# A hyperbolic projection mixed one batch ahead, with three buffers and folded attention vectors

## The chip, the cores and the metric

The kernel runs on one core of a Trainium2 chip. The metric is the device time of one execution in microseconds. TensorE multiplies, VectorE and ScalarE work element by element, GpSimd computes and issues indirect transfers, SyncE issues the other transfers. The engines run their own instruction lists and meet only at semaphores.

## The reference

A graph network of two layers on 12500 nodes of 256 features and 200000 edges: graph attention, token attention, a hyperbolic graph layer, a mixture of experts. The part that matters here is the end of the second step and the node-wise part of the third:

```python
x = x + out_x @ W_out + b_out                # token attention, L0_ffn
u = layernorm(x)                             # eps 1e-5
h_raw = u @ W.T + b                          # L1_gnn
h_dir = h_raw / max(norm(h_raw), 1e-12)
h_mag = sigmoid(u @ mag_w.T + mag_b) * 1.5
h = h_dir * h_mag
scores = h[src] @ attn_w[:256] + h[tgt] @ attn_w[256:]
```

The kernel needs per node the row `h`, its dot product with the first half of `attn_w` (kept beside the row in `b_table`) and that with the second half (kept in `dst_score`).

## The kernel before

The nodes are 98 tiles of 128 rows, taken as NB = 14 batches of T = 7 tiles. The program is a sequence of stages; `hyp_project` is the one after the token attention and ahead of the second edge stage. Each stage ends before the next begins.

Per batch `hyp_project` does the following. SyncE loads x (896 KB) and the slice weights `swt` (1792 KB) into one of two buffers (`load`). GpSimd adds `b_out` to all of x (L1551). TensorE mixes (`mix`, L1645): per tile four 128x128 blocks of `swt` times `w_comb`, into banks 4 to 7 in turn. VectorE adds the bank to x (`update`, L1572), which frees the bank, then makes the statistics (L169, L174), and after ScalarE's root (L188) the reciprocal and the shift (L180, L182). ScalarE normalises (L195). TensorE transposes (L208, banks 0 and 1), ScalarE copies back (L199), and TensorE projects (`project`, L1658, banks 2 and 3). VectorE adds the bias to give `raw` (L1592), copies the magnitude column (L1593) and makes both attention dots (L1587). ScalarE squares `raw` with a sum (L1623) and then takes the exponential and the square root of the norm (L1626, L1627), each with its table load. VectorE turns these into one factor per row (L1599 to L1605), scales the rows (L1608) and the dots (L1610, L1611), and SyncE stores x and the rows (`store`).

Order is set by hand, by each engine's list and its semaphore waits. TensorE's list is project(b), mix(b+1), project(b+1), mix(b+2). Tile i of a mix waits until the update has freed the bank of tile i-4 (L1643). VectorE's list is, for each b: update(b), statistics, scale, shift, results of b. Two batches make one turn of a loop on every engine (`Fori`). The helper class `Front` holds the loading, statistics, normalising and transposing that other stages use as well.

Of the kernel before, what the change touches and what calls it, by code (L numbers as in the profile page):

```python
# [1466 lines left out]
def hyp_project(nc, c, w, w_comb):  # L1467


    with ExitStack() as ctx:  # L1470
# [3 lines left out]
        def sem(name):  # L1474
# [9 lines left out]
        att = sb("att", [P, 2, D])  # L1484
        mag_b = sb("mag_b", [P, 1])
        raw = sb("raw", [P, T, D])
        z = sb("z", [P, T])
        junk = sb("junk", [P, 2, 2, D])
# [5 lines left out]
        dots = sb("dots", [P, 2, T])  # L1494
        act_junk = sb("act_junk", [P, D])
        swt_loaded = [sem("swt_loaded0"), sem("swt_loaded1")]
        x_stored = [sem("x_stored0"), sem("x_stored1")]
        rows_stored = [sem("rows_stored0"), sem("rows_stored1")]
        (w_loaded, mixed, x_mixed, w_turned, w_ready, projected, raw_made, squared, norm_made, ez_made, dv, scored, bias_added) = (sem(s) for s in (
            "w_loaded", "mixed", "x_mixed", "w_turned", "w_ready", "projected", "raw_made", "squared", "norm_made", "ez_made", "dv", "scored", "bias_added"))  # L1500
        dotted, x_biased, passed_sp = sem("dotted"), sem("x_biased"), sem("passed_sp")
        V = 5
        with nc.Block() as block:
            @block.sync
            def _(sp):
                sp.dma_start(b_out[:, :], spread_row(w["L0_ffn_b_out"], D)).then_inc(w_loaded, 16)
                sp.dma_start(b_row[:, :], spread_row(w["L1_gnn_b"], D)).then_inc(w_loaded, 16)
                sp.dma_start(att[:, :, :].rearrange("p a d -> p (a d)"), spread_row(w["L1_gnn_attn_w"].rearrange("o d -> (o d)"), 2 * D)).then_inc(w_loaded, 16)
                sp.dma_start(mag_b[:, :], spread_row(w["L1_gnn_mag_b"], 1)).then_inc(w_loaded, 16)
                sp.dma_start(wg[:, :, :], w["L1_gnn_W"].rearrange("(c p) n -> p c n", p=P)).then_inc(w_loaded, 16)  # L1510
                sp.dma_start(w_ext[:, :, D:], w["L1_gnn_mag_w"].rearrange("one (c p) -> p c one", p=P), allow_slow_non_contiguous=True).then_inc(w_loaded, 16)
                for p in range(2):
                    sp.sem_inc(rows_stored[p], 16)

                def load(b, p):
                    f.load(sp, nc, c.x1, b, p)
                    nc.sync.dma_start(swt[:, p, :, :], c.swt.rearrange("n p k -> p n k")[:, bass.ds(b * T, T), :]).then_inc(swt_loaded[p], 16)

                def store(b, pair, p):
                    sp.wait_ge(x_mixed, 1 + (b + 1) * T)  # L1520
                    sp.sem_inc(passed_sp, 1)
                    nc.sync.dma_start(tiles_of(c.x2, b), f.x[:, p, :, :]).then_inc(x_stored[p], 16)
                    sp.wait_ge(scored, b + 1)
                    sp.sem_inc(passed_sp, 1)
                    nc.sync.dma_start(tiles_of(c.b_table, b), rows[:, p, :, :]).then_inc(rows_stored[p], 16)

                for p in range(2):
                    load(p, p)
                with sp.Fori(0, NB // 2 - 1) as pair:
                    for p in range(2):  # L1530
                        b = pair * 2 + p
                        store(b, pair, p)
                        sp.wait_ge(x_stored[p], 16 * pair + 16)
                        sp.sem_inc(passed_sp, 1)
                        sp.wait_ge(projected, 1 + (b + 1) * T)
                        sp.sem_inc(passed_sp, 1)
                        load(b + 2, p)
                for p in range(2):
                    store(NB - 2 + p, None, p)
                for p in range(2):  # L1540
                    sp.wait_ge(x_stored[p], 16 * (NB // 2))
                    sp.wait_ge(rows_stored[p], 16 + 16 * (NB // 2))

            @block.gpsimd
            def _(pool):
                pool.wait_ge(w_loaded, 96)
                with batches(pool) as pair:
                    for p in range(2):
                        pool.wait_ge(f.loaded[p], 16 * pair + 16)
                        pool.sem_inc(passed_sp, 1)  # L1550
                        op = nc.gpsimd.tensor_tensor(f.x[:, p, :, :], f.x[:, p, :, :], b_out[:, :].rearrange("p (o d) -> p o d", o=1).broadcast_to([P, T, D]), ALU.add)  # L1551
                        op.then_inc(x_biased, 1)

            @block.vector
            def _(dve):
                prime(dve, x_mixed, raw_made, dotted)
                v = nc.vector
                v.memset(dots[:, :, :], 0.0)
                v.memset(rows[:, :, :, :], 1.0)
                dve.wait_ge(w_loaded, 96)  # L1560
                dve.wait_ge(w_turned, 1)
                op = v.tensor_copy(w_ext[:, :, 0:D], c.bank[4][:, :].rearrange("p (c n) -> p c n", c=2))
                op.then_inc(w_ready, 1)
                with batches(dve) as pair:
                    for p in range(2):
                        b = pair * 2 + p

                        def update():
                            dve.wait_ge(x_biased, b + 1)
                            for i in range(T):  # L1570
                                dve.wait_ge(mixed, b * T + i + 1)
                                v.tensor_tensor(f.x[:, p, i, :], f.x[:, p, i, :], c.bank[4 + i % 4][:, 0:D], ALU.add).then_inc(x_mixed, 1)  # L1572
                            dve.wait_ge(x_mixed, 1 + (b + 1) * T)

                        f.vector(dve, nc, b, pair, p, update)

                        def chain(op, n):

                            op.then_inc(dv, 1)
                            dve.wait_ge(dv, b * V + n)  # L1580
# [9 lines left out]
                        for i in range(T):  # L1590
                            dve.wait_ge(projected, 1 + b * T + i + 1)
                            v.tensor_tensor(raw[:, i, :], c.bank[2 + i % 2][:, 0:D], b_row[:, :], ALU.add)  # L1592
                            v.tensor_copy(z[:, i:i + 1], c.bank[2 + i % 2][:, D:D + 1]).then_inc(raw_made, 1)  # L1593
                            if i:
                                dot(i - 1)
                        dot(T - 1)
                        v.tensor_scalar(z[:, :], z[:, :], mag_b[:, 0:1], None, ALU.add).then_inc(bias_added, 1)
                        dve.wait_ge(norm_made, b + 1)
                        chain(v.tensor_scalar(norm[:, :], norm[:, :], 1e-12, None, ALU.max), 1)  # L1599

                        dve.wait_ge(ez_made, b + 1)
                        chain(v.tensor_scalar(ez[:, :], ez[:, :], 1.0, None, ALU.add), 2)
                        chain(v.reciprocal(factor[:, :], ez[:, :]), 3)
                        chain(v.reciprocal(norm[:, :], norm[:, :]), 4)
                        chain(v.scalar_tensor_tensor(factor[:, :], factor[:, :], 1.5, norm[:, :], ALU.mult, ALU.mult), 5)  # L1605
                        dve.wait_ge(rows_stored[p], 16 * pair + 16)
                        for i in range(T):
                            v.tensor_scalar(rows[:, p, i, 0:D], raw[:, i, :], factor[:, i:i + 1], None, ALU.mult)  # L1608
                        dve.wait_ge(dotted, 1 + (b + 1) * T)
                        v.tensor_tensor(rows[:, p, :, D + 1], dots[:, 0, :], factor[:, :], ALU.mult)  # L1610
                        v.tensor_tensor(c.dst_score[:, bass.ds(b * T, T)], dots[:, 1, :], factor[:, :], ALU.mult).then_inc(scored, 1)  # L1611
                        dve.wait_ge(scored, b + 1)
# [693 lines left out]
```

## Time and profile before

| | us |
|---|---|
| median of 3 runs | 7160.22 (7159.63 to 7163.59) |
| the profiled execution | 7159.01 |
| its span, first to last instruction | 7156.8 |
| TensorE busy in the span | 4883.5 (68%) |
| VectorE busy | 4477.2 (63%) |
| GpSimd busy | 3888.5 (54%) |
| ScalarE busy | 2379.9 (33%) |

The mean granted clock of TensorE over the span is 0.708 of 2.4 GHz. Shares over the whole span average stages with different limits, and the stage of the change is 480 us of 7157, from its first transfer at 3219.26 to its last store issued at 3699.57; it has to be read in its own window. In the rows below, a line is: start, duration (of all the instructions merged in it), engine, line of the kernel, operation, what it writes and reads, count; in brackets how long the engine stood before it and what released it.

### The profile page before, as it was taken

Reading aid. Unit: us, or ns where it says so; the run is one execution under the profiler, and the core shown is the slowest. Engines: PE = TensorE matmul, PEld = TensorE weight load, DVE = VectorE, ACT = ScalarE, POOL = GpSimd, SP = SyncE. Lnnn points to the kernel's source line nnn. Section 1 sums busy time; section 2 is a strip of 40 time slices with the busy share of each in tenths; the row PEclk is TensorE's granted clock in tenths of the full one; section 3 lists DMA queues with packets and bytes.
Section 4 is the critical chain, followed back from the end, with each engine's and each line's share of the span. In section 5 each row is a group of like instructions: output and inputs, shape, how many; then the busy total and the mean of one; then the engine's idle time right before and its main releaser. Section 6 shows DMA issues by size and latency. Waiting matters only on the chain. (4 is left out here: it accounts for less than half of the span.)

```text
span 7156.8 us, 105011 instructions
## 1 busy us (share of the span) xinstructions
PE 4883.5 (68%) x22295; PEld 3542.3 (49%) x22296; DVE 4477.2 (63%) x16263; ACT 2379.9 (33%) x5008; POOL 3888.5 (54%) x3787
## 2 busy tenths in 40 slices
PE   6577777777677468866756666666666644379999
PEld 5455545555455345545534334343433433368888
DVE  5567677676776767655556666666666665544444
ACT  4333333333333124423333333232332324422222
POOL 0677777777777200001127777777777745524444
PEclk8555555555555689978877777777777765589999
DMA  4222222222222431214433333433333336444444
GB/s 123 74 59 57 58 59 57 59 58 57 59 58 55 127 97 69 73 44 143 139 111 107 106 107 107 107 107 107 107 106 107 106 99 209 160 85 67 67 68 63
DMA packets 469842, 648.87 MB, mean 91 GB/s; under 512 B 115396, under 2 KB 354693, under 8 KB 469413
## 3 DMA queue, kind: packets, MB, share of 16 engines
q0 software_dynamic: 173680, 387.99, 23.0%
q1 hardware_dynamic: 295837, 257.99, 11.8%
q14 instruction: 297, 2.43, 0.1%
q8 instruction: 28, 0.46, 0.0%
HBM read 497.89 MB, written 147.77 MB: 90 GB/s over the span
## 5 line engine op out<-in xcount | busy, mean ns | idle before, releaser
L696 POOL DMA_INDIRECT ea_rows<-a_table,ea_src_now x1664 | 1608.9, 967 | 653.5 <-issue 469.3
L696 POOL DMA_INDIRECT eb_rows<-b_table,eb_src_now x1664 | 1599.8, 961 | 566.5 <-issue 476.4
L943 PE MATMUL bank<-ea_msg,ea_hot 128*128 128x136 f32 x3328 | 1136.7, 497 | 85.8 <-DVE ea_msg L820 83.7
L943 PE MATMUL bank<-eb_rows,eb_hot 128*128 128x257 f32 x3328 | 1072.7, 459 | 83.4 <-DVE eb_hot L824 82.1
L943 PEld LDWEIGHTS bank<-ea_msg,ea_hot 128*128 128x128 f32 x3328 | 883.5, 331 | 206.4 <-issue 104.0
L842 DVE TENSOR_TENSOR b_sums<-b_sums,bank 128x257 f32 x1664 | 704.3, 423 | 254.9 <-PE bank L943 186.6
L842 DVE TENSOR_TENSOR a_sums<-a_sums,bank 128x136 f32 x1664 | 490.0, 294 | 392.6 <-PE bank L943 347.9
L943 PEld LDWEIGHTS bank<-eb_rows,eb_hot 128*128 128x128 f32 x3328 | 585.6, 213 | 271.9 <-issue 112.5
L2098 POOL DMA_INDIRECT out<-ex_y,ex_token x212 | 350.8, 1655 | 525.1 <-DVE ex_y L2192 508.9
L1551 POOL TENSOR_TENSOR x_hp<-x_hp,hp_b_out 128x1792 f32<-128x1792 f32 x14 | 55.4, 3956 | 1036.8 <-DMA x_hp<-x 1036.8
L824 DVE TENSOR_SCALAR eb_hot<-ramp_row,eb_place,eb_weight 128x128 f32<-128x128 f32 x1664 | 564.9, 362 | 22.6 <-ACT eb_weight L866 22.6
L853 ACT ACTIVATE eb_away<-bank,minus_ramp 128x512 f32<-128x512 f32 x416 | 286.1, 688 | 709.8 <-PE bank L890 709.8
L820 DVE TENSOR_TENSOR ea_msg<-ea_rows,ea_weight 128x128 f32<-128x128 f32 x1664 | 444.9, 285 | 38.8 <-ACT ea_weight L866 38.8
L729 DVE TENSOR_SCALAR ea_hot<-ramp_row,ea_place 128x128 f32<-128x128 f32 x1664 | 467.8, 296 | 0.0
L2219 ACT ACTIVATE ex_hid<-bank,ex_now 128x128 f32<-128x128 f32 x848 | 242.4, 368 | 661.6 <-PE bank L2138 661.6
L853 ACT ACTIVATE ea_away<-bank,minus_ramp 128x512 f32<-128x512 f32 x416 | 285.8, 687 | 518.7 <-PE bank L890 518.7
L2138 PE MATMUL bank<-ex_xt,ex_now 128*128 128x128 f32 x3392 | 420.7, 277 | 25.9 <-issue 22.6
L2138 PEld LDWEIGHTS bank<-ex_xt,ex_now 128*128 128x128 f32 x3392 | 396.8, 192 | 38.2 <-issue 36.7
L2148 PE MATMUL bank<-b_sums,ex_hid 128*128 x1696 | 401.0, 379 | 0.0
L1762 POOL DMA_INDIRECT routed<-fr_xn,fr_place x196 | 202.8, 1035 | 244.8 <-DVE fr_place L1858 189.0
L2148 PEld LDWEIGHTS bank<-b_sums,ex_hid 128*128 128x128 f32 x1696 | 306.1, 190 | 32.9 <-issue 0.2
L897 PE MATMUL bank<-ea_dst_parts,ea_node_of 128*128 x1664 | 312.3, 206 | 13.0 <-ACT ea_node_of L855 13.0
(493 smaller groups left out, 8258.7 us busy)
## 6 DMA issues: line engine op xcount, KB each, us to landing
ex_xs<-routed SPq DMA_DIRECT2D x212, 129.5 KB, 2.0
ea_rows<-a_table,ea_src_now POOLq DMA_INDIRECT x1664
eb_rows<-b_table,eb_src_now POOLq DMA_INDIRECT x1664
swt<-st_swt SPq DMA_DIRECT2D x14, 1792.0 KB, 6.5
hp_swt<-swt SPq DMA_DIRECT2D x14, 1792.0 KB, 12.0
b_table<-hp_rows SPq DMA_DIRECT2D x14, 903.0 KB, 6.3
fr_h<-b_table SPq DMA_DIRECT2D x14, 903.0 KB
x_gp<-x SPq DMA_DIRECT2D x14, 896.0 KB, 5.3
```

The costliest lines, as they stand in the source:

```text
L696: nc.gpsimd.indirect_dma_start(rows[:, p, s, :], None, table, bass.IndirectOffsetOnAxis(ap=src_now[:, p, s:s + 1], axis=0)).then_inc(gathe ...
L729: return v.tensor_scalar(hot[:, q % 2, s, :], c.ramp_row[:, :], place[:, p, q * Q + s:q * Q + s + 1], None, ALU.is_equal)
L820: message = v.tensor_tensor(msg[:, q % 2, s, 0:HEADS * HC].rearrange("p (h c) -> p h c", h=H), rows[:, p, k, 0:HEADS * HC].rearrange("p (h ...
L824: one_hot = v.tensor_scalar(hot[:, q % 2, s, :], c.ramp_row[:, :], place[:, p, k:k + 1], weight[:, 0, k:k + 1], ALU.is_equal, ALU.mult)
L842: v.tensor_tensor(acc[:, bass.ds(n * width, width)], acc[:, bass.ds(n * width, width)], ring[s][:, 0:width], ALU.add).then_inc(added, 1)
L853: nc.scalar.activation(away[:, q % 2, :], spread_bank[q % 2][:, :], ACT.Abs, bias=c.minus_ramp[:, 0:1]).then_inc(away_made, 1)
L897: op = nc.tensor.matmul(s_bank[:, k * 3 * H:(k + 1) * 3 * H], node_of[:, q % 2, s * P:(s + 1) * P], dst_parts[:, bass.ds(n * 3 * H, 3 * H) ...
L943: nc.tensor.matmul(ring[k % Q][:, 0:width], hot[:, k // Q % 2, k % Q, :], rhs, start=True, stop=True).then_inc(summed, 1)
L2098: nc.gpsimd.indirect_dma_start(c.out, bass.IndirectOffsetOnAxis(ap=token[:, q:q + 1], axis=0), y[:, q, :], None, compute_op=ALU.add).then_ ...
L2138: op = t.matmul(c.bank[2 + q % 2][:, k * P:(k + 1) * P], now[:, q, ch * FF + k * P:ch * FF + (k + 1) * P], xt[:, q % 2, ch * P:(ch + 1) * ...
L2148: op = t.matmul(c.bank[4 + q % 2][:, 0:D], hid[:, q % 2, k * P:(k + 1) * P], weights[:, bass.ds(expert, 1), UPW + k * D:UPW + (k + 1) * D] ...
L2219: op = nc.scalar.activation(hid[:, q % 2, k * P:(k + 1) * P], c.bank[2 + q % 2][:, k * P:(k + 1) * P], ACT.Relu, bias=now[:, q, W1 + k:W1 ...
```

## The change

`hyp_project` is written anew; nothing else differs.

- x and `swt` have three buffers (DEEP = 3). TensorE mixes batches 0 and 1 first, and then project(b) is followed by mix(b+2).
- VectorE does, for each b: scales(b), update and statistics of b+1, results(b).
- The attention vectors are multiplied into the projection's weights once at the start: `w_ext` has D+3 columns (weights, magnitude, two attention columns), and the bias's share of the dots goes into `att_bias`. The two dot products per tile on VectorE are gone; a copy of three columns (`said`) and one addition per batch (`biased`) are there instead. `ez` is handled ahead of `norm`.
- The first load stands ahead of the weights' loads. x and `swt` of a batch signal one semaphore, so GpSimd's addition waits for both.
- All loops over the batches are written out.

TensorE's list at the turn from one batch to the next; before, with `xn_hp` the normalised x, `xt_hp` its transpose:

```order
L1658 MATMUL bank<-hp_w_ext,xt_hp 128x257 x2
L1655 REGISTER_ALU
L1658 MATMUL bank<-hp_w_ext,xt_hp 128x257 x2
L1641 ISA
L1643 ISA
L1645 MATMUL bank<-w_comb,hp_swt 128x256 x16
L1643 REGISTER_ALU
L1645 MATMUL bank<-w_comb,hp_swt 128x256 x4
...
L208 MATMUL bank<-ident,xn_hp 128x128 x4
L1658 MATMUL bank<-hp_w_ext,xt_hp 128x257 x2
```

and now, from the weights' folding to the second project part (`hp_b_wide` is the bias spread over columns):

```order
L1660 MATMUL bank<-ident,hp_wg 128x128 x4
L1663 MATMUL bank<-hp_att,hp_wg 128x2 x4
L1666 MATMUL bank<-hp_att,hp_b_wide 128x2 x2
L1677 MATMUL bank<-w_comb,hp_swt 128x256 x56
L1688 MATMUL bank<-ident,hp_xn 128x128 x4
...
L1696 MATMUL bank<-hp_w_ext,hp_xt 128x259 x4
L1677 MATMUL bank<-w_comb,hp_swt 128x256 x28
L1688 MATMUL bank<-ident,hp_xn 128x128 x4
```

The rows between project parts read alike; what moved is which batch the 28 mixing products belong to: the next before, the next but one now, so the first project part has 56 of them ahead of it.

VectorE's list from one batch to the next, before:

```order
L1608 TENSOR_SCALAR hp_rows<-hp_raw,hp_factor 128x256 x7
L1610 TENSOR_TENSOR hp_rows<-hp_dots,hp_factor 128x7
L1611 ISA
L1611 TENSOR_TENSOR dst_score<-hp_dots,hp_factor 128x7
L1569 REGISTER_ALU
L1572 TENSOR_TENSOR x_hp<-x_hp,bank 128x256
...
L169 BN_STATS stats_hp<-x_hp 128x6 x7
L174 BN_AGGR mv_hp<-stats_hp 128x2 x7
L180 RECIPROCAL rstd_hp<-sd_hp 128x7
L182 SCALAR_TENSOR_TENSOR shift_hp<-mv_hp,rstd_hp 128x7
L1592 TENSOR_TENSOR hp_raw<-bank,hp_b_row 128x256
```

and now:

```order
L1602 TENSOR_SCALAR hp_rows<-hp_raw,hp_factor 128x256 x7
L1603 TENSOR_TENSOR dst_score<-hp_biased,hp_factor 128x7
L1604 TENSOR_TENSOR hp_rows<-hp_biased,hp_factor 128x7
L1581 RECIPROCAL hp_rstd<-hp_sd 128x7
L1582 SCALAR_TENSOR_TENSOR hp_shift<-hp_mv,hp_rstd 128x7
L1569 TENSOR_TENSOR hp_x<-hp_x,bank 128x256 x7
L1572 BN_STATS hp_stats<-hp_x 128x6 x7
L1575 BN_AGGR hp_mv<-hp_stats 128x2 x7
L1588 TENSOR_TENSOR hp_raw<-bank,hp_b_row 128x256
```

Reciprocal and shift moved ahead of the update, and belong to a batch that was updated one turn earlier; update, statistics and aggregates still stand between the rows of one batch and the `raw` of the next.

The diff, cut to its core:

```diff
-        f = Front(nc, ctx, "hp")
-        swt = sb("swt", [P, 2, T, INNER])
+        x = sb("x", [P, DEEP, T, D])
+        swt = sb("swt", [P, DEEP, T, INNER])
...
-        w_ext = sb("w_ext", [P, 2, D + 1])
+        w_ext = sb("w_ext", [P, 2, D + 3])
...
+                def load(b):
+                    nc.sync.dma_start(x[:, b % DEEP, :, :], tiles_of(c.x1, b)).then_inc(loaded[b % DEEP], 16)
+                    nc.sync.dma_start(swt[:, b % DEEP, :, :], c.swt.rearrange("n p k -> p n k")[:, b * T:(b + 1) * T, :]).then_inc(loaded[b % DEEP], 16)
+
+                load(0)
...
+                for b in range(1, DEEP):
+                    load(b)
+                for b in range(NB):
+                    sp.wait_ge(x_mixed, (b + 1) * T)
+                    nc.sync.dma_start(tiles_of(c.x2, b), x[:, b % DEEP, :, :]).then_inc(stored[b % DEEP], 16)
+                    if b:
+                        sp.wait_ge(rows_made, b)
+                        nc.sync.dma_start(tiles_of(c.b_table, b - 1), rows[:, (b - 1) % 2, :, :]).then_inc(rows_stored[(b - 1) % 2], 16)
+                        if b - 1 + DEEP < NB:
+                            sp.wait_ge(xn_made, b * T)
+                            sp.wait_ge(stored[(b - 1) % DEEP], 16 * ((b - 1) // DEEP + 1))
+                            load(b - 1 + DEEP)
...
+                for b in range(NB):
+                    pool.wait_ge(loaded[b % DEEP], 32 * (b // DEEP + 1))
...
+                def results(b):
+
+                    for i in range(T):
+                        dve.wait_ge(projected, b * T + i + 1)
+                        v.tensor_tensor(raw[:, i, :], c.bank[2 + i % 2][:, 0:D], b_row[:, :], ALU.add)
+                        v.tensor_copy(said[:, i, :], c.bank[2 + i % 2][:, D:D + 3]).then_inc(raw_made, 1)
+                    dve.wait_ge(raw_made, (b + 1) * T)
+                    v.tensor_tensor(biased[:, :, :], said[:, :, :], att_bias[:, :].rearrange("p (o r) -> p o r", o=1).broadcast_to([P, T, 3]), ALU.add).then_inc(biases_added, 1)
+                    dve.wait_ge(ez_made, b + 1)
+                    chain(v.tensor_scalar(ez[:, :], ez[:, :], 1.0, None, ALU.add))
+                    chain(v.reciprocal(factor[:, :], ez[:, :]))
+                    dve.wait_ge(norm_made, b + 1)
...
-                        def dot(i):
-
-                            dve.wait_ge(raw_made, 1 + b * T + i + 1)
-                            dve.wait_ge(dotted, 1 + b * T + max(i - 1, 0))
-                            for a in range(2):
-                                op = v.tensor_tensor_reduce(junk[:, i % 2, a, :], raw[:, i, :], att[:, a, :], 1.0, 0.0, ALU.mult, ALU.add, dots[:, a, i:i + 1])
-                            op.then_inc(dotted, 1)
...
+                update(0)
+                for b in range(NB):
+                    scales(b)
+                    if b + 1 < NB:
+                        update(b + 1)
+                    results(b)
...
+                for ch in range(2):
+                    for a in range(2):
+                        t.matmul(c.bank[5][:, ch * 2:ch * 2 + 2], wg[:, a, ch * P:(ch + 1) * P], att[:, :, a], start=(a == 0), stop=(a == 1))
...
+                mix(0)
+                mix(1)
+                for b in range(NB):
+                    project(b)
+                    if b + 2 < NB:
+                        mix(b + 2)
```

## Rows read from the trace of the kernel before

**Rows 1.** Stretches (us, then busy of PE, PEld, DVE, ACT, POOL; clock, DMA share, GB/s).

```profile
3400.00:3460.00 60.00, 41.81 (x174) 33.48 (x173) 32.03 (x134) 22.90 (x52) 7.91 (x2) 0.86 0.47 153
3406.50:3420.50 14.00, 6.08 (x27) 4.91 (x28) 8.31 (x23) 1.39 (x3) 3.95 (x1) 0.85 0.98 322
```

**Rows 2.** Groups by form, 3220 to 3710 us (busy us, mean ns; idle before, releasers).

```profile
L1645 PE MATMUL bank<-w_comb,hp_swt 128*128 128x256 f32 x784 | 184.8, 396 | 40.5 <-DVE x_hp L1572 34.2 <-issue 6.3
L1587 DVE CUSTOM_DVE_ANT_0 hp_junk<-hp_raw,hp_att 128x256 f32<-128x256 f32 x196 | 73.6, 418 | 0.0
L208 PE MATMUL bank<-ident,xn_hp 128*128 128x128 f32 x196 | 48.3, 353 | 91.3 <-ACT xn_hp L195 91.3
L182 DVE SCALAR_TENSOR_TENSOR shift_hp<-mv_hp,rstd_hp 128x7 f32<-128x7 f32 x14 | 21.6, 1540 | 0.5
```

**Rows 3.** Timeline of one batch, TensorE.

```profile
3406.67 5.45 PE L1645 MATMUL bank<-w_comb,hp_swt 128*128 128x256 f32 x24 [2.39 <-DVE x_hp L1572]
...
3419.87 1.18 PE L208 MATMUL bank<-ident,xn_hp 128*128 128x128 f32 x4 [7.75 <-ACT xn_hp L195]
...
3424.25 1.03 PE L1658 MATMUL bank<-hp_w_ext,xt_hp 128*128 128x257 f32 x4
...
3429.26 7.07 PE L1645 MATMUL bank<-w_comb,hp_swt 128*128 128x256 f32 x32
...
3439.22 7.13 PE L1645 MATMUL bank<-w_comb,hp_swt 128*128 128x256 f32 x24 [2.90 <-DVE x_hp L1572]
...
3451.51 1.18 PE L208 MATMUL bank<-ident,xn_hp 128*128 128x128 f32 x4 [5.15 <-ACT xn_hp L195]
```

**Rows 4.** The same timeline, VectorE, ScalarE and GpSimd.

```profile
3412.61 2.38 DVE L169 BATCH_NORM_STATS2 stats_hp<-x_hp 128x6 f32<-128x256 f32 x7
...
3415.12 3.95 POOL L1551 TENSOR_TENSOR x_hp<-x_hp,hp_b_out 128x1792 f32<-128x1792 f32 x1 [29.37 <-DMA x_hp<-x]
3415.15 0.58 DVE L174 BATCH_NORM_AGGREGATE mv_hp<-stats_hp 128x2 f32<-128x6 f32 x7 [0.15 <-DVE stats_hp L169]
...
3416.33 2.77 DVE L182 SCALAR_TENSOR_TENSOR shift_hp<-mv_hp,rstd_hp 128x7 f32<-128x7 f32 x1
...
3431.64 0.19 ACT L1623 ACTIVATION_READ_ACCUMULATOR hp_act_junk<-hp_raw 128x1 f32 x1
...
3434.65 0.21 ACT L1627 ACTIVATE hp_norm<-hp_square 128x7 f32<-128x7 f32 x1
...
3434.89 0.17 DVE L1599 TENSOR_SCALAR hp_norm<-hp_norm 128x7 f32<-128x7 f32 x1 [3.20 <-ACT hp_norm L1627]
...
3435.98 1.93 DVE L1608 TENSOR_SCALAR hp_rows<-hp_raw,hp_factor 128x256 f32<-128x256 f32 x7
...
3438.75 1.42 DVE L1572 TENSOR_TENSOR x_hp<-x_hp,bank 128x256 f32<-128x256 f32 x4 [0.69 <-DVE dst_score L1611]
```

**Rows 5.** The 14 loads of swt, from issue to landing.

```profile
DMA to landing us min/median/max: 11.4/12.0/15.3
```

**Rows 6.** Timeline of the start of the stage and of its last project part.

```profile
3223.39 0.56 SPq L1517 DMA_DIRECT2D hp_swt<-swt  x1
...
3228.60 1.11 PE L1635 MATMUL bank<-ident,hp_wg 128*128 128x128 f32 x4 [10.73 <-DMA hp_w_ext<-L_gnn_mag_w]
3229.82 0.69 DVE L1562 COPY hp_w_ext<-bank 128x512 f32<-128x512 f32 x1 [5.96 <-PE bank L1635]
...
3236.03 15.31 PE L1645 MATMUL bank<-w_comb,hp_swt 128*128 128x256 f32 x56 [6.32 <-issue]
...
3256.48 1.18 PE L208 MATMUL bank<-ident,xn_hp 128*128 128x128 f32 x4 [5.14 <-ACT xn_hp L195]
...
3679.93 1.19 PE L208 MATMUL bank<-ident,xn_hp 128*128 128x128 f32 x4 [5.15 <-ACT xn_hp L195]
```

More of the change, by code:

```diff
@@ L1467, in hyp_project @@
 def hyp_project(nc, c, w, w_comb):
+    DEEP = 3
     with ExitStack() as ctx:
@@ L1519, in store @@
[L1519 to L1539, printed above, removed]
@@ L1544, in _ @@
+                sp.wait_ge(rows_made, NB)
+                nc.sync.dma_start(tiles_of(c.b_table, NB - 1), rows[:, (NB - 1) % 2, :, :]).then_inc(rows_stored[(NB - 1) % 2], 16)
+                for q in range(DEEP):
+                    sp.wait_ge(stored[q], 16 * len(range(q, NB, DEEP)))
+                for p in range(2):
+                    sp.wait_ge(rows_stored[p], 16 * (NB // 2))
             @block.gpsimd
             def _(pool):
[L1546 to L1552, printed above, removed]
+                pool.wait_ge(w_loaded, 112)
@@ new lines, in chain, with update @@
+                def chain(op):
+                    op.then_inc(dv, 1)
+                    chained[0] += 1
+                    dve.wait_ge(dv, chained[0])
+                def update(b):
+                    dve.wait_ge(x_biased, b + 1)
+                    for i in range(T):
+                        dve.wait_ge(mixed, b * T + i + 1)
+                        now = x[:, b % DEEP, i, :]
+                        v.tensor_tensor(now, now, c.bank[4 + i % 4][:, 0:D], ALU.add).then_inc(x_mixed, 1)
+                    for i in range(T):
+                        dve.wait_ge(x_mixed, b * T + i + 1)
+                        op = v.bn_stats(stats[:, i, :], x[:, b % DEEP, i, :])
+                    chain(op)
+                    for i in range(T):
+                        op = v.bn_aggr(mv[:, b % 2, i, :], stats[:, i, :])
+                    op.then_inc(mv_made, 1)
@@ new lines, in scales @@
+                def scales(b):
+                    dve.wait_ge(sd_made, b + 1)
+                    chain(v.reciprocal(rstd[:, :], sd[:, :]))
+                    v.scalar_tensor_tensor(shift[:, :], mv[:, b % 2, :, 0], -1.0, rstd[:, :], ALU.mult, ALU.mult).then_inc(shift_made, 1)
+                def results(b):
+                    for i in range(T):
+                        dve.wait_ge(projected, b * T + i + 1)
[7 more added lines that the diff above has]
+                    dve.wait_ge(norm_made, b + 1)
+                    chain(v.tensor_scalar(norm[:, :], norm[:, :], 1e-12, None, ALU.max))
+                    chain(v.reciprocal(norm[:, :], norm[:, :]))
+                    chain(v.scalar_tensor_tensor(factor[:, :], factor[:, :], 1.5, norm[:, :], ALU.mult, ALU.mult))
+                    if b >= 2:
+                        dve.wait_ge(rows_stored[b % 2], 16 * (b // 2))
+                    for i in range(T):
+                        v.tensor_scalar(rows[:, b % 2, i, 0:D], raw[:, i, :], factor[:, i:i + 1], None, ALU.mult)
+                    v.tensor_tensor(c.dst_score[:, b * T:(b + 1) * T], biased[:, :, 2], factor[:, :], ALU.mult)
+                    chain(v.tensor_tensor(rows[:, b % 2, :, D + 1], biased[:, :, 1], factor[:, :], ALU.mult))
+                    dve.sem_inc(rows_made, 1)
@@ L1614, in _, with root_variance @@
             @block.scalar
             def _(act):
[L1616 to L1627 removed]
+                def root_variance(b):
+                    act.wait_ge(mv_made, b + 1)
+                    nc.scalar.activation(sd[:, :], mv[:, b % 2, :, 1], ACT.Sqrt, bias=c.eps[:, 0:1]).then_inc(sd_made, 1)
@@ new lines, in _ @@
+                root_variance(0)
+                for b in range(NB):
+                    act.wait_ge(shift_made, b + 1)
+                    for i in range(T + 1):
+                        if i < T:
+                            if b:
+                                act.wait_ge(turned, (b - 1) * T + i + 1)
+                            nc.scalar.activation(xn[:, i, :], x[:, b % DEEP, i, :], ACT.Identity, bias=shift[:, i:i + 1], scale=rstd[:, i:i + 1]).then_inc(xn_made, 1)
+                        if i >= 1:
+                            if b:
+                                act.wait_ge(projected, (b - 1) * T + i)
+                            act.wait_ge(turned, b * T + i)
+                            nc.scalar.copy(xt[:, i - 1, :], c.bank[(i - 1) % 2][:, 0:D]).then_inc(xt_made, 1)
+                    for i in range(T):
+                        act.wait_ge(raw_made, b * T + i + 1)
+                        nc.scalar.activation(act_junk[:, :], raw[:, i, :], ACT.Square, accum_out=square[:, i:i + 1]).then_inc(squared, 1)
+                        act.wait_ge(squared, b * T + i + 1)
+                    act.wait_ge(biases_added, b + 1)
+                    nc.scalar.activation(ez[:, :], biased[:, :, 0], ACT.Exp, scale=-1.0).then_inc(ez_made, 1)
+                    nc.scalar.activation(norm[:, :], square[:, :], ACT.Sqrt).then_inc(norm_made, 1)
+                    if b + 1 < NB:
+                        root_variance(b + 1)
@@ L1636, in _, with mix @@
+                for ch in range(2):
+                    for a in range(2):
+                        t.matmul(c.bank[5][:, ch * 2:ch * 2 + 2], wg[:, a, ch * P:(ch + 1) * P], att[:, :, a], start=(a == 0), stop=(a == 1))
+                pe.wait_ge(b_spread, 1)
+                for a in range(2):
+                    op = t.matmul(c.bank[6][:, 0:2], b_wide[:, a, :], att[:, :, a], start=(a == 0), stop=(a == 1))
                 op.then_inc(w_turned, 1)
                 pe.wait_ge(w_ready, 1)
-                def mix(b, pair, p):
-                    pe.wait_ge(swt_loaded[p], 16 * pair + 16)
+                def mix(b):
+                    pe.wait_ge(loaded[b % DEEP], 32 * (b // DEEP + 1))
@@ L1659, in project @@
                             op.then_inc(projected, 1)
-                mix(0, 0, 0)
-                with pe.Fori(0, NB // 2 - 1) as pair:
-                    for p in range(2):
-                        project(pair * 2 + p, p)
-                        mix(pair * 2 + p + 1, pair + p, 1 - p)
-                project(NB - 2, 0)
-                mix(NB - 1, NB // 2 - 1, 1)
-                project(NB - 1, 1)
+                mix(0)
+                mix(1)
+                for b in range(NB):
+                    project(b)
+                    if b + 2 < NB:
+                        mix(b + 2)
```

137 lines of the change are left out of this document (52 added, 85 removed).

## The prediction

> **What bounds the stage now.** I read four views in this order: busy time by stretch, groups of instructions for the stage (3220 to 3710 us of the span), the timeline of one batch, and the transfers. The change touches only `hyp_project`, 14 batches of 7 tiles.
>
> The stretches [rows 1] show no full engine in the stage: in 60 us TensorE is busy 41.8, VectorE 32.0, ScalarE 22.9, and the transfers take 0.47 of the DMA engines. So it is a chain of waits. The groups [rows 2] say where TensorE stands: before the transposes (L208) it idles 91.3 us in all, for the normalised x of ScalarE, and inside the mixing products (L1645) 40.5 us, of which VectorE's update of x is the releaser of 34.2.
>
> One batch on the timeline [rows 3, 4] gives the cycle. Call M the start of a mix (3429.26). Four tiles of mixing take 7.07 us; then the four banks are full and TensorE stands for 2.90 us (2.39 in the next batch up), because VectorE is still in the tail of the batch before. The last three tiles take 7.13 or 5.45 us. Then TensorE stands 5.15 to 7.90 us more, for update, statistics, scale and shift of the batch that it has just mixed. The project part begins at 1.2 GHz (four transpose records in 1.18 us) after every such stand. The 13 steps from the first project part (3256.48) to the last (3679.93) average 423.45 / 13 = 32.57 us [rows 6].
>
> **Part 1: mixing one batch ahead.** Now the mix of batch b+2 stands behind project(b), so the statistics of batch b+1 are made while nobody waits for them, and project(b+1) follows the mix directly. The 5.15 to 7.90 us stand goes. What is late next is worked out from M again.
>
> (a) Tiles 0 to 3 of the mix: 7.07 us at 2.4 GHz [rows 3].
>
> (b) Tile 4 still needs VectorE to free a bank, and VectorE still must finish the tail first. The tail hangs on ScalarE: its last square ends at 3431.83, two table loads follow, and the root of the norm is ready at 3434.86, M + 5.60 [rows 4]. Nothing of that is changed; the squares start behind ScalarE's own copies, not behind the attention dots. From there VectorE had 3434.89 to 3438.75, 3.86 us, to its first update of x. Of the five short steps at its head the two on `ez` now run before the norm arrives, so 1.09 us (3434.89 to 3435.98) becomes about 0.65. The seven row products and two score products, 3435.98 to about 3438.1, stay. Then the scales of the next batch are added: a reciprocal and a short multiply, 0.4 us by their spacing. The loop's back edge of about 0.5 us goes (stand 2.90 against 2.39). So the first update is done, and TensorE resumes, at about M + 9.25: a stand of 2.2 us in (b).
>
> (c) Tiles 4 to 6: 5.45 us. All seven of the mixes that resumed after 2.39 or 2.40 us of standing ran at this length; of the six after 2.89 to 2.93 us four took 7.13. With 2.2 us I take 5.45.
>
> (d) Project, from the end of the mix, Q. The transposes no longer wait, for ScalarE has the first two tiles of xn done. But VectorE first finishes update, statistics and aggregates of the batch mixed last: in the row, statistics from 3412.61 and aggregates to 3415.73, against a mix that ended at 3412.12, so Q + 3.6 [rows 3, 4]. Only then comes the first `raw`, and it has two banks. The third projection starts therefore at about Q + 4.2 instead of Q + 2.9 (0.7 for the first transposes and copy, two tiles at 1.09): a new stand of 1.3 us, which the change puts there. From the third projection (3424.25) to the next mix (3429.26) is 5.0 us. Sum 9.2 us.
>
> Period: 7.07 + 2.2 + 5.45 + 9.25 = 24.0 us, against 32.57.
>
> **Part 2: the attention vectors in the weights.** Two 256-wide dot products per tile leave VectorE (196 of them [rows 2], 73.6 us busy), and two columns join each projection. I price this at nothing on the path: before, the dots fitted between projections that TensorE set at 1.09 us per tile, and the squares ended later than they did. What it buys is that VectorE catches up after its late start in (d), as it then spends about 0.5 us per tile and not 1.09. Without this part the lag of (d) would stay to the end of the project part.
>
> **Part 3: three buffers and the load.** The load of batch b+2 is issued when the rows of b-1 are made, as before in place, M + 9 to 9.5. It lands 11.4, 12.0 or 15.3 us (least, median, most) later [rows 5], M + 21 to M + 24.8; the mix that needs it starts at M + 24.0. Hidden with the median by 2.5 us, late by 0.8 with the most. The burst itself fills the engines (0.98 at 322 GB/s for 14 us [rows 1]), 4.5 MB per batch, so transfers alone would allow a period of 14 us. GpSimd's add of 3.95 us now waits for both transfers, so it lies at M + 21.5 to 25.5, across the start of the next mix. This matters, since the short multiply that makes the shift took 2.77 us while GpSimd's add ran, and ended with it (3419.10 against 3419.07) [rows 4]; its mean over the stage is 1540 ns [rows 2]. That cost leaves the path. But a like operation, `biased`, comes at M' + 0.7 of the next mix, held at most to M' + 1.7 and needed at M' + 2.6. Cost nothing.
>
> The Trainium skill (SBUF — State Buffer, on the shared port pair) says that a VectorE operation with two SBUF inputs and a GpSimd operation that reads SBUF exclude each other for the whole of the one that began first. The row agrees for the multiply (2.77 us); by the rule `biased` is such an operation too, which no row here shows. By the page it would be held as I assume above; were it free, the sum would be the same.
>
> **Part 4: start and end.** Before, the first mix began at 3236.03, 12.6 us after its swt was issued (3223.39) [rows 6]. Now that load is issued first, about 3.7 us earlier, and the small weights queue behind it. No row shows small loads behind 2.7 MB: they land at the earliest with no delay (3229, then swt at 3232 decides, -4 us) and at the latest behind part of the next load (3240). I take 3234. The folding adds six small products and two copies: 1.9 us from weights (3228.60) to ready becomes about 5, so the first mix starts at 3239, 3 us later. Then 15.3 us of mix, and a second mix of 12.5 before the first project: Q0 = 3266.8, 10.3 us later than the first project of before. Twelve periods of 24.0 and one project: the mix-less batch begins its tail at 3266.8 + 288 + 9.25 = 3564.1. The last project waits for its scales, 9.4 us on: 3573.5, against 3679.93. The end is alike but for 0.4 us. Gain 106.8 us.
>
> **Sum.** The profiled execution took 7159.01 us; 7159.0 - 106.8 = 7052. The median of the runs shown is 1.2 higher, so I predict 7053.
>
> **Rivals.**
> *A. The load is late and GpSimd's add holds `biased`.* At a landing of 15.3 us TensorE waits 0.8; the add then starts with the mix, ends at M' + 3.95 and `biased` at M' + 4.2, which delays exponential, norm and tail by 1.6. Twelve periods at 2.4 give 29 us: 7082. For it: the shift row. Against: the median of 12.0.
> *B. The clock falls after each stand.* Then (c) takes 7.13, and the project's head runs at 1.2 GHz, 1 us more: 2.7 x 12 = 32, so 7085. For it: four of thirteen mixes. Against: the stands of 2.2 and 1.3 are shorter than any that cost the clock.
> *C. Slower.* The transfers are the mechanism: load b+2 is issued only at M + 9.4, so if it takes over 23.5 us from issue to landing, the period passes 32.9 and all is lost; at 26 us the period is 35.4 and the time 7160 + 30 = 7190. It would need twice the median and half the rate of rows 1.
> *D. The stand in (d) isn't there and the weights land early.* -1.3 x 12 - 6 = -22: 7031.
> *E. It doesn't run ahead:* some wait ties the mix to its own project again; then only table and back edges go and the longer start stays, 7150 to 7165.
>
> **Chances.** Forecast (7040 to 7068) 0.62; A 0.13, B 0.11, C 0.03, D 0.06, E 0.05. The range runs from 7036 to 7098: it takes in A, B and most of D. Within 0.2% (14 us) is what a measurement of this kernel can't tell from no change; faster 0.93, same 0.04, slower 0.03.
>
> **What would show it.** Steady distance between mixes of 24.0 us; inside a mix one stand near 2.2 us released by the update of x, then 5.45 us; no stand over 1 us before the transposes but at the last batch; a stand near 1.3 us before the third projection, released by `raw`; the GpSimd add ending 1 to 3 us into the next mix, with `biased` long beside it; first mix near 3239. I am wrong if TensorE waits for swt at the head of mixes, if the tail of ScalarE (two table loads) is not what VectorE waits for, or if the granted clock in the middle stays at 0.86 rather than over 0.95.

## The result

The changed kernel took 7051.65 us (median of 4 runs, 7047.32 to 7052.29) beside 7159.93 for the kernel before: a ratio of 0.9848, interval 0.9831 to 0.9865. The forecast was 7053. The profiled execution took 7051.65 us, its span is 7049.9, the mean granted clock over the span 0.710.

The span is 106.9 us shorter. To see how much of that is the stage's, I measure the stage in each trace in the same way, from SyncE's first issue in it to its issue of the last rows. That was 3219.26 to 3699.57, 480.3 us; it is now 3218.67 to 3598.12, 379.5 us. So 100.9 us come from the stage, and 6.0 from parts of the program that the change doesn't touch. Those parts, span minus stage, were 6676.5 us before and 6670.5 after, and between 6671.7 and 6685.1 in the experiments below. So they vary by more than those 6 us, and not only by chance: the last stage of the program (`experts`), from its first to its last transfer issued, takes 824.9 to 826.2 us in the three traces that have the old `hyp_project` and 818.5 to 821.6 in the ten that have the new one, though its own code is the same. Why is open; no run here shows it. The stage's own length is therefore the finer measure, and the experiments are read by it. It comes from one traced execution of each kernel, in which a single mix more or less at the lower clock makes 1.7 us, so I read nothing into differences of a few us.

A steady stretch of the kernel after (us; busy of PE, PEld, DVE, ACT, POOL; clock, DMA share, GB/s), for [rows 1]:

```profile
3400.00:3460.00 60.00, 51.12 (x243) 42.84 (x242) 33.60 (x127) 31.15 (x79) 8.78 (x3) 1.00 0.54 171
```

TensorE is busy 51.1 of 60 us instead of 41.8, and the granted clock is 1.00 instead of 0.86 (shares of 2.4 GHz). Its groups in the stage, which answer to [rows 2], with the busy and idle columns as there:

```profile
L1677 PE MATMUL bank<-w_comb,hp_swt 128*128 128x256 f32 x784 | 182.6, 393 | 29.9 <-DVE hp_x L1569 28.9 <-DVEq L1616 1.0
L1696 PE MATMUL bank<-hp_w_ext,hp_xt 128*128 128x259 f32 x392 | 104.4, 394 | 12.8 <-DVE hp_said L1589 9.0 <-ACT hp_xt L1643 3.8
L1688 PE MATMUL bank<-ident,hp_xn 128*128 128x128 f32 x196 | 35.8, 277 | 9.5 <-ACT hp_xn L1638 9.5
L1591 DVE TENSOR_TENSOR hp_biased<-hp_said,hp_att_bias 128x21 f32<-128x21 f32 x14 | 13.9, 990 | 0.5
L1582 DVE SCALAR_TENSOR_TENSOR hp_shift<-hp_mv,hp_rstd 128x7 f32<-128x7 f32 x14 | 2.3, 166 | 0.5
```

The idle time ahead of the transposes fell from 91.3 to 9.5 us, which is one stand, at the last batch. The short multiply fell from 1540 to 166 ns, and `biased` now has the long mean instead. New is 9.0 us of waiting for VectorE (`said`) ahead of projections. One batch on the timeline, against [rows 3, 4]:

```profile
3408.32 5.45 PE L1677 MATMUL bank<-w_comb,hp_swt 128*128 128x256 f32 x24 [2.27 <-DVE hp_x L1569]
...
3413.61 0.60 PE L1688 MATMUL bank<-ident,hp_xn 128*128 128x128 f32 x4
...
3417.66 1.12 PE L1696 MATMUL bank<-hp_w_ext,hp_xt 128*128 128x259 f32 x4 [0.69 <-DVE hp_said L1589]
...
3420.93 3.99 POOL L1550 TENSOR_TENSOR hp_x<-hp_x,hp_b_out 128x1792 f32<-128x1792 f32 x1 [20.13 <-DMA hp_swt<-swt]
...
3422.78 7.07 PE L1677 MATMUL bank<-w_comb,hp_swt 128*128 128x256 f32 x32
...
3423.51 1.45 DVE L1591 TENSOR_TENSOR hp_biased<-hp_said,hp_att_bias 128x21 f32<-128x21 f32 x1
```

The transposes carry no wait and run at 2.4 GHz, four records in 0.60 us instead of 1.18. From mix to mix it is 3422.78 - 3398.99 = 23.8 us.

### The profile page after: what moved, and what is told of

Same layout as the page of the kernel before. It is cut to its first block and busy times, and to the rows that moved or that the text cites. A ratio compares the mean times of both kernels' runs of the same rounds, so it can differ in the third digit from the quotient of the medians.

```text
span 7049.9 us, 103932 instructions
## 1 busy us (share of the span) xinstructions
PE 4848.3 (69%) x22307; PEld 3519.7 (50%) x22308; DVE 4404.0 (62%) x15874; ACT 2370.1 (34%) x5002; POOL 3889.1 (55%) x3787
## 5 line engine op out<-in xcount | busy, mean ns | idle before, releaser
L824 DVE TENSOR_SCALAR eb_hot<-ramp_row,eb_place,eb_weight 128x128 f32<-128x128 f32 x1664 | 570.2, 366 | 22.7 <-ACT eb_weight L866 22.7
L1550 POOL TENSOR_TENSOR hp_x<-hp_x,hp_b_out 128x1792 f32<-128x1792 f32 x14 | 55.8, 3986 | 937.1 <-DMA hp_att_bias<-L_gnn_mag_b 681.1
```

Source lines behind the costliest of these rows:

```text
L824: one_hot = v.tensor_scalar(hot[:, q % 2, s, :], c.ramp_row[:, :], place[:, p, k:k + 1], weight[:, 0, k:k + 1], ALU.is_equal, ALU.mult)
```

## The experiments

All are compared by the length of the stage; the times are medians with ratios to the kernel before on the same chip.

| run | time, us | ratio (interval) | stage, us |
|---|---|---|---|
| before | 7159.93 | 1 | 480.3 |
| loops written out | 7160.06 | 0.9989 (0.9979, 0.9998) | 479.6 |
| before, no GpSimd add | 7140.96 | 0.9965 (0.9952, 0.9978) | 454.6 |
| change, not mixed ahead | 7125.06 | 0.9940 (0.9923, 0.9956) | 451.1 |
| change, two buffers | 7310.58 | 1.0196 (1.0179, 1.0213) | 634.8 |
| change, dots put back | 7111.49 | 0.9919 (0.9902, 0.9935) | 432.6 |
| change | 7051.65 | 0.9848 (0.9831, 0.9865) | 379.5 |
| change, dots, no GpSimd add | 7053.44 | 0.9851 (0.9835, 0.9868) | 375.0 |
| change, no GpSimd add | 7047.67 | 0.9847 (0.9831, 0.9863) | 372.5 |
| change, weights first | 7048.09 | 0.9837 (0.9822, 0.9852) | 372.7 |
| update inside the waits | 7033.47 | 0.9825 (0.9809, 0.9842) | 356.9 |
| and statistics early | 7029.04 | 0.9818 (0.9801, 0.9834) | 352.7 |
| and GpSimd's add placed | 6996.72 | 0.9762 (0.9748, 0.9775) | 326.2 |

**Is it the mixing ahead?** The changed kernel with this order:

```diff
-                update(0)
                 for b in range(NB):
+                    update(b)
                     scales(b)
-                    if b + 1 < NB:
-                        update(b + 1)
                     results(b)
...
-                mix(1)
                 for b in range(NB):
                     project(b)
-                    if b + 2 < NB:
-                        mix(b + 2)
+                    if b + 1 < NB:
+                        mix(b + 1)
```

SyncE's store of x moves behind the rows' store and the next load to match.

> The changed kernel with the mix of a batch put back directly ahead of its own project part (mix b+1 after project b, update, scales, results of the same batch); folding, three buffers, written-out loops and load order stay. Theory (the gain is the stand of 5.15 to 7.90 us before the transposes): the stand comes back at 5.15 us, without the part that GpSimd's add put on the shift, as that add now comes later. Period 7.1 + 2.2 + 5.5 or 7.1 + 5.15 + 10 = 30.5 us, time about 7135 (7128 to 7150). Rival (folding and written-out loops bring the gain): time stays near 7053 to 7070.

Its groups (TensorE's transposes and VectorE's short multiply, busy and idle as above) show the stand back, and the multiply free:

```profile
L1686 PE MATMUL bank<-ident,hp_xn 128*128 128x128 f32 x196 | 47.9, 350 | 67.5 <-ACT hp_xn L1636 67.5
L1582 DVE SCALAR_TENSOR_TENSOR hp_shift<-hp_mv,hp_rstd 128x7 f32<-128x7 f32 x14 | 2.3, 166 | 0.5
```

All 14 stands are 4.82 us, the period is 30.0 us (13 steps from 3263.20 to 3653.54), and the stage is 451.1. So the order of mixing is worth 71.7 us of the stage, and everything else in the change 29.2 us. The time, 7125, is 3 us below the range I gave; the period was 0.5 us shorter than I expected, as the stands before the transposes were 4.82 and not 5.15 us and those inside the mix 2.0 and not 2.2.

Those 29.2 us are hardly the folding, the buffers or the loops. The short multiply takes 166 ns here and 1540 before: GpSimd's addition, which now waits for both loads, comes later and doesn't meet it. The kernel before without that addition, a run further down, has a stage of 454.6 us, only 3.5 more than this one. By that comparison most of the 29.2 us is the hold of the multiply.

**Are the written-out loops worth anything?** The kernel before with `for pair in range(...)` instead of the loops of this stage.

> The kernel before with only the loops over batches written out in this stage. Theory: only the back edges go, about 0.5 us in every second batch on VectorE, so 3 to 6 us: 7154 to 7157, a difference that can't be measured. Rival (loop overhead was a good part of the 107 us): 7130 or less.

The stage shrank by 0.7 us, and the ratio's interval ends just below 1. The back edges did go (the idle time ahead of the mixing products fell from 40.5 to 34.7 us), but the stand ahead of the transposes rose from 91.3 to 101.7: what VectorE saved there went into the hold of the short multiply that makes the shift (mean 2371 ns instead of 1540). The runs without GpSimd's addition, below, are about that hold. The rival falls.

**Is the third buffer needed?** `DEEP = 2` in the changed kernel.

> The changed kernel with two buffers for x and swt (DEEP = 2) and the same issue rule, so the load of a batch is issued when the mix that needs it could begin. Theory: each mix waits from the end of project to the rows (8.5 us), the issues (1) and the landing (12), then runs without a stand: period 21.5 + 12.5 + 9.2 = 43 us, time about 7053 + 12 x 19 = 7280 (7240 to 7300). Rival (the third buffer isn't needed, transfers are fast enough): under 7080.

```profile
3351.19 14.04 PE L1677 MATMUL bank<-w_comb,hp_swt 128*128 128x256 f32 x56 [21.81 <-DMA hp_swt<-swt]
```

TensorE's timeline: ahead of each mix from the third on it now stands 21.4 to 22.2 us for the load, as worked out (21.5). Then 56 records run without a stand, but partly at 1.2 GHz (13.9 to 15.3 us and not 12.3), which I had not counted; hence 7310 and not 7280, above the range I gave. Mixing ahead with two buffers would have been slower than before by 2%.

**Is folding the attention vectors worth nothing?** The changed kernel, with both dots per tile computed again as extra work, their results unused:

```diff
+                    for a in range(2):
+                        op = v.tensor_tensor_reduce(junk[:, i % 2, a, :], raw[:, i, :], att_wide[:, a, :], 1.0, 0.0, ALU.mult, ALU.add, dots[:, a, i:i + 1])
```

> The changed kernel with the two attention dot products per tile put back on VectorE as extra work, their results unused. Theory (part 2 costs nothing on the path): VectorE then spends 1.09 us per tile, as TensorE does; its late start stays, the last projection comes 0.2 us later, the dots end 2.1 us after the project part, ahead of ScalarE's squares. 0 to 0.4 us per batch: 7052 to 7058. Rival (folding is what lets the ahead-mixing pay): VectorE's lag of 1.3 us or more goes into the tail of each batch, over 1.3 x 12: 7068 or more.

The stage went from 379.5 to 432.6 us: my theory falls. The timeline (VectorE, GpSimd, TensorE) shows that it isn't the 0.42 us of a dot:

```profile
3421.52 3.97 POOL L1555 TENSOR_TENSOR hp_x<-hp_x,hp_b_out 128x1792 f32<-128x1792 f32 x1 [26.00 <-DMA hp_swt<-swt]
...
3421.81 3.97 DVE L1595 CUSTOM_DVE_ANT_0 hp_junk<-hp_raw,hp_att_wide 128x256 f32<-128x256 f32 x1
...
3426.68 3.48 PE L1713 MATMUL bank<-hp_w_ext,hp_xt 128*128 128x259 f32 x8 [2.91 <-DVE hp_said L1603]
```

One dot lasts 3.97 us; it begins 0.3 us after GpSimd's addition and ends 0.3 us after it. Both its inputs are in SBUF. In 11 of the 14 batches one dot is held like this, for 3.7 to 4.2 us. The next `said` is late by that, and TensorE stands 2.91 us for it; after that VectorE is behind for the rest of the batch, and stands inside the mix reach 5.96 us. Whether the hold is all of it was asked by leaving the addition out (so x lacks `b_out`), in this kernel and in the changed one:

```diff
-                    nc.gpsimd.tensor_tensor(now, now, b_out[:, :].rearrange("p (o d) -> p o d", o=1).broadcast_to([P, T, D]), ALU.add).then_inc(x_biased, 1)
+                    pool.sem_inc(x_biased, 1)
```

> The kernel with the dots put back (run e_dots), and GpSimd's addition of b_out left out, only its signal kept; so x lacks b_out. In e_dots the first dot after GpSimd's start took 3.97 us instead of 0.42, its length, and 53 us were lost in the stage. Theory (the dots are slow only because GpSimd's add, which now falls into the results part, shuts them out): the stage falls from 432.6 to within 5 us of the changed kernel's 379.5, time 7050 to 7062. Rival (the 5.8 us of dot work per batch on VectorE are themselves the loss): the stage stays at 425 or more, time 7100 and up. Between: shares.

The stage is 375.0 us with the dots and without the addition. The dots themselves cost 2.5 us against the same kernel without them (372.5), as I had worked out for them; the hold, with what the clock lost by the longer stands, was the other 50 of 53.

> The changed kernel with GpSimd's addition of b_out left out, only its signal kept; x lacks b_out. Theory (its add hides: `biased` is held up to 1.45 us and still comes before ScalarE's last square; only the two b_wide products at the start, 2.2 us each by it, are on the path): stage 374 to 378 instead of 379.5, time within 6 us of the changed kernel's. Rival (the add costs in each batch): 12 x 0.5 or more, stage under 372.

The changed kernel without the addition has a stage of 372.5, 7.0 us less, more than I expected and at the rival's edge. But it isn't a cost in every batch. All twelve of its stands inside the mix are 2.21 to 2.36 us; the changed kernel has ten of 2.21 to 2.37, and two of 2.69 and 2.81, where `biased` came out late. The first mix starts 19.7 instead of 21.9 us into the stage. And one mix instead of three runs its last tiles partly at 1.2 GHz. The start makes 2.1 of the 7.0 us, the clock 3.4 and the two longer stands 1.0.

**How much did the same addition cost before?** The kernel before without it.

> The kernel before with GpSimd's addition of b_out left out, only its signal kept; x lacks b_out. Theory (of the stand before the transposes, 5.15 us are VectorE and ScalarE's chain and the rest, 19 us in all, is the hold of the shift by that addition): every stand is 5.15 us, stage 480.3 to about 461, time about 7141. Rival (the longer stands come from the loop or from the clock): stage over 474.

```profile
L208 PE MATMUL bank<-ident,xn_hp 128*128 128x128 f32 x196 | 47.5, 347 | 72.0 <-ACT xn_hp L195 72.0
```

The group of the transposes: idle 72.0 us instead of 91.3 [rows 2], all 14 stands 5.14 or 5.15 us. That is the 19 us expected; the stage is shorter by 25.7, the rest mostly because the mixing products were at the higher clock longer (busy 177.0 instead of 184.8 us). After all its 13 stands inside the mix, seven of 2.4 us and six of 2.9, TensorE kept the clock, where before four of the six of 2.9 lost it.

**Does the order of the first loads matter?** The changed kernel with `load(0)` behind the small weights.

> The changed kernel with the small weights loaded ahead of the first batch again. Theory (part 4: small loads behind 2.7 MB come late): the weights are there about 3.5 us earlier after the stage's first issue, the first mix begins when swt has landed, 2 to 4 us earlier; stage 379.5 to about 377, which the total can't show. Rival (no queueing; the start is bound by the folding): the first mix is not earlier, stage 379 or more.

TensorE's first mix and VectorE's `b_wide`, in this run:

```profile
3227.60 0.48 DVE L1609 TENSOR_SCALAR hp_b_wide<-ones,hp_b_col 128x128 f32<-128x128 f32 x2 [4.65 <-DMA hp_att_bias<-L_gnn_mag_b]
...
3234.92 14.80 PE L1676 MATMUL bank<-w_comb,hp_swt 128*128 128x256 f32 x56 [3.84 <-DMA hp_swt<-swt]
```

and in the changed kernel:

```profile
3234.19 4.29 DVE L1610 TENSOR_SCALAR hp_b_wide<-ones,hp_b_col 128x128 f32<-128x128 f32 x2 [11.63 <-DMA hp_att_bias<-L_gnn_mag_b]
...
3234.24 3.97 POOL L1550 TENSOR_TENSOR hp_x<-hp_x,hp_b_out 128x1792 f32<-128x1792 f32 x1 [681.12 <-DMA hp_att_bias<-L_gnn_mag_b]
...
3240.52 15.19 PE L1677 MATMUL bank<-w_comb,hp_swt 128*128 128x256 f32 x56 [0.98 <-DVEq L1616]
```

The weights are there 8.6 us after the first issue and not 15.5, and the first mix starts after 15.9 and not 21.9 us: 6.0 us earlier, more than the 2 to 4 expected. Most of what the weights gain is the issue: SyncE issues the last of them 3.1 us after the stage's first and not 8.0. And I had not seen that the GpSimd addition, released by the same weights, holds the two `b_wide` products (4.29 instead of 0.48 us); by the run without the addition, 2.1 us of that are on the path.

**A faster version.** What is left in the changed kernel is a stand of 2.27 us in the mix, one of 0.69 before the third projection, and the start. VectorE idles while ScalarE works on the norm, with banks waiting to be emptied, so the first three updates of the mix can go there, and the next load goes ahead of the rows' store:

```diff
+                    if b + 2 < NB:
+                        mixin(b + 2, 0)
+                        mixin(b + 2, 1)
                     dve.wait_ge(ez_made, b + 1)
...
+                    if b + 2 < NB:
+                        mixin(b + 2, 2)
                     dve.wait_ge(norm_made, b + 1)
```

> The changed kernel, with the update of tiles 0 to 2 of the batch being mixed moved into VectorE's waits for ScalarE in the results part, and the next load issued ahead of the rows' store. Theory (the mid-mix stand of 2.2 us is only VectorE's order): the stand goes, the stand of 0.7 before the third projection stays; period 23.8 to 21.6 us, and fewer cold mixes; stage about 350 to 355, time about 7025. Rival (the wait moves: the norm chain or the load is late): period stays over 23, time 7045 or more.

356.9 us, 2 above what I expected, with a period of 22.7 and not 21.6. The stand in the mix is gone (idle 1.6 us in all instead of 29.9), but stands of 0.8 to 1.6 us ahead of the transposes came up. `dst_score` has a mean of 697 ns and the shift 647, and in six batches one of the seven row products takes 4.1 us instead of 0.35: the hold again, at another place, as the load and the addition with it come earlier.

> The same, and also the statistics of the first six tiles made while the mix still runs, and the small weights loaded ahead of the first batch. Theory: `raw` of the first tile comes 1.6 us after the mix instead of 3.6, so the third projection doesn't wait: period about 20.6 us, and the first mix starts 3 us earlier; stage about 335 to 342, time about 7010. Rival (TensorE isn't the bound; the tail through ScalarE sets the period): within 6 us of e_inter.

352.7, only 4.2 us less, where I expected 335 to 342. The first mix starts 4.7 us earlier in the stage, which is all of it; the period stayed (22.9 us), as the rival had it. But the timeline of this run (GpSimd, VectorE, TensorE) shows another reason than the rival's:

```profile
3373.75 5.65 DVE L1619 TENSOR_SCALAR hp_rows<-hp_raw,hp_factor 128x256 f32<-128x256 f32 x7
3374.38 4.08 POOL L1549 TENSOR_TENSOR hp_x<-hp_x,hp_b_out 128x1792 f32<-128x1792 f32 x1 [19.05 <-DMA hp_swt<-swt]
...
3398.57 3.97 POOL L1549 TENSOR_TENSOR hp_x<-hp_x,hp_b_out 128x1792 f32<-128x1792 f32 x1 [20.12 <-DMA hp_swt<-swt]
3398.61 3.96 DVE L1620 TENSOR_TENSOR dst_score<-hp_biased,hp_factor 128x7 f32<-128x7 f32 x1
...
3403.89 0.93 PE L1705 MATMUL bank<-ident,hp_xn 128*128 128x128 f32 x4 [1.29 <-ACT hp_xn L1655]
...
3408.32 1.12 PE L1713 MATMUL bank<-hp_w_ext,hp_xt 128*128 128x259 f32 x4 [1.02 <-DVE hp_said L1601]
```

The addition falls on `dst_score` in three batches, on a row product in five (the seven products of a batch then take 5.65 us and not 1.93), and on the shift and the other score product in one each. The row products have only one tensor among their inputs, and the factor per row. So the last run puts the addition where VectorE has none of these, by a wait more:

```diff
                     pool.wait_ge(loaded[b % DEEP], 32 * (b // DEEP + 1))
+                    if b >= 3:
+                        pool.wait_ge(shift_made, b - 1)
```

> Run e_inter2 with one wait more: GpSimd's addition for a batch starts only once VectorE has made the shift of the batch two earlier, so that it lies between the shift and the next `biased`, where VectorE has no operation with two inputs in SBUF. In e_inter2 the addition fell on dst_score (3.96 instead of 0.16 us), and TensorE then stood about 1.2 us before the transposes and 1.0 before the third projection. Theory (that hold is the whole of both stands): both go, period 23.0 to about 20.5 us, stage 353 to 325 or 330, time about 7003. Rival (VectorE or the tail through ScalarE sets the period, the hold hides): stage over 345.

```profile
3407.18 4.00 POOL L1551 TENSOR_TENSOR hp_x<-hp_x,hp_b_out 128x1792 f32<-128x1792 f32 x1 [16.35 <-DVE hp_shift L1596]
...
3400.00:3460.00 60.00, 59.10 (x290) 50.56 (x289) 38.07 (x156) 36.95 (x95) 11.99 (x3) 1.00 0.66 226
```

The addition now begins when the shift is made, and in the stretch (second line, columns as in [rows 1]) TensorE is busy 59.1 of 60 us at the full clock. The period is 20.3 us (first projections of two batches at 3349.94 and 3370.28), the stage 326.2 us, the time 6996.72, which beats the changed kernel by 55 us. With one wait added and nothing taken away, 26.5 us of stage went.

## Why the prediction was right, and where it wasn't

The time came out 1.4 us from the forecast, but that close agreement is partly chance: the stage gave 100.9 us where I had 106.8, and 6.0 us came from outside the stage, which no term of the sum had. Without them it would have been 7058, still in the range.

- (a) and (b): four tiles 7.07 as said, the stand 2.2 forecast and 2.21 to 2.37 in ten of twelve batches. Right. In two batches it was 2.69 and 2.81. There GpSimd's addition ended late and `biased` with it, which is rival A in small: 3349.83 + 3.99 is 2.85 us into the mix. Rival A's own landing of 15.3 us was the second load of the stage's start; the later ones of the kernel before took 11.4 to 12.7.
- (c): 5.45 us in nine of twelve mixes, but 7.01 or 7.13 in three, after stands of 2.21, 2.81 and 2.27. The step from the rows of before, that a stand under 2.4 us doesn't cost the clock, was wrong. In the two runs of it without the addition the clock was lost once each, after stands of 2.21 and 2.26, while eleven others of that size kept it. And in the kernel before without the addition six stands of 2.9 us kept it, as did two of 2.91 and 3.02 with the weights first. So the stand's length alone doesn't decide. The three mixes cost 5 us that the sum lacked, a quarter of what rival B charged for (c).
- (d): the stand before the third projection exists, released by VectorE, at 0.69 instead of 1.3 us. The first `raw` came at 3.3 us after the mix and not 3.6, and the two projections ahead took 0.3 longer. From the mix's end to the next mix it was 9.0 against 9.25. The period: 23.8 against 24.0.
- Part 2, folding priced at nothing: this step failed. It weighed the dots by their 0.42 us and not by what they would meet. The prediction had the row for this (the shift at 2.77 us), and it had moved GpSimd's addition into the results part, but asked only for `biased` what it would meet there and not for the dots. With mixing ahead and one signal for both loads the dots cost 53 of the 101 us. Folding isn't a side dish of this change; half of the gain hangs on it, or on keeping the addition away from the dots. It didn't show in the total because the change has both.
- Part 3: the load was hidden. GpSimd's addition began 12.2 us after the issue of swt (3408.72 to 3420.93), near the median taken. `biased` had a mean of 990 ns, held in eight batches; in two of them it came out at M + 2.9 and 3.0, past the 2.6 at which it was needed, and in the others it stayed off the path. The Trainium skill (SBUF — State Buffer, on the shared port pair) is borne out for more operations than the one row of before: the addition `biased`, the dots and `dst_score`, all with two inputs in SBUF, each lasted until GpSimd's addition was done or 0.3 us longer.
- Part 4: weights at 3234.2 (3234 forecast), first mix at 3240.5 (3239). Counted from the stage's first issue that is 21.9 us and not 19.7. The missing 2.1 us are the held `b_wide`; the run without the addition has 19.7. From the first project part (3268.48) to the last (3579.26) it took 310.8 us where I had 306.7: the 5 us of (c), with the other terms 0.9 better. These two make up the stage's shortfall of 5.9, but for some tenths.

Of the rivals, C (transfers) and E (it doesn't run ahead) are out: no mix waited for swt. Of D, the weights didn't land early and the stand in (d) was there, at half its size. The prediction says that its range takes in most of D; D's own figure, 7031, lies below 7036.

## What to carry to other kernels

When a load is moved, follow what it releases: here an addition on GpSimd, and ask of each VectorE operation that it can newly meet whether it is of a kind that was held here: one with two tensors from SBUF, or a product of an SBUF tensor with a factor per row. Such an operation costs the rest of GpSimd's, not its own length; a wait that puts GpSimd's work where VectorE has none of them can be worth more than any saved instruction (26.5 us here). And an operation that seems free in the row of before is free only among the neighbours it has there.

## What the runs showed of the hardware

VectorE operations of 0.16 to 0.42 us lasted 3.96 to 3.97 us when GpSimd's addition of 3.97 us had begun just before (dst_score 3398.61, dot 3421.81). The updates that read a bank and `raw` kept their 0.42 us beside such an addition, and so did the statistics (up to 0.43) and the reciprocal (0.20), which read one tensor. One input tensor is no safeguard, though: `b_wide` (4.29 instead of 0.48 us for two) and the row products (4.1 instead of 0.35), one tensor from SBUF times a factor per row, were held as well, which I had not expected. And among twelve stands, nearly all of 2.2 to 2.4 us, TensorE's clock fell in one, two or three, from one run to the next; each time that cost 1.6 to 1.7 us.
